# Six middle channel groups of two dense layers computed by seven block products in place of eight

## The diff under test

The six middle channel groups of each dense layer (512 outputs each, groups 1 to 6) are regrouped: a new group joins 256 columns of one old group with 256 columns of the next. The tokens (2 x 512), the input rows (2 x 2048) and the columns (2 x 256) are each cut in two, and the 2 x 2 by 2 x 2 block product is formed by seven block products ("sweeps") in place of eight, in the Winograd form of Strassen's scheme. A sweep is 4 token tiles x 16 products of 128 x 128 by 128 x 256. VectorE forms four sums of activations once per layer (S1 to S4, 128 x 8192 each, in four instructions each) and, for each group, four differences of weights (T1 to T4, two instructions of 128 x 2048 each). Five of the ring's pairs of slots hold a group's blocks and one is loaded ahead, each pair being reloaded when its last sweep is done. ScalarE saves three partial results per tile row from PSUM to SBUF (SVA, SVB), and VectorE adds them to the quarters of the output (128 x 256), takes their statistics, and leaves them in a small buffer (SPL), from which SyncE stores them to DRAM. The sums S1 to S4 stand in the memory that held the layer's outputs, so the outputs of groups 0 to 6 stay in DRAM until the last group, when each token tile's 3584 columns are brought back. The first and the last channel group go as before, but the first group's outputs are stored to DRAM as well. The residual of the last token tile is also kept in DRAM in the second layer.

The diff, cut to its core:

```diff
+SWEEPS = ("M2", "M1", "P5", "P3", "P6", "P7", "P4")
+S_PLACE = {"S1": 0, "S4": 8192, "S2": 16384, "S3": 24576}
+GROUP_UNITS = ("B21", "B11", "B12", "B22")
+def pair_of(G, role):
+    base = {"B11": 1, "T": 3, "B21": (0, 5)[G % 2], "B12": (2, 4)[G % 2], "B22": (4, 2)[G % 2]}[role]
+    return (base + 2 * (G // NG)) % 6
...
+def group_columns(G):
+    g = G % NG
+    return 512 * (1 + 2 * (g // 2)) + 256 * (g % 2)
...
+    def spill_first(self, e, layer, hf):
+        e.dma_start(out=AP(self.u_h[layer].tensor, 4 * hf * 128 * 3584, [[3584, 128], [128 * 3584, 4], [1, 512]]),
+                    in_=AP(self.SP0, 2048 * hf, [[4096, 128], [512, 4], [1, 512]])).then_inc(self.l_first[hf], 16)
+    def spill_quarter(self, e, G, q):
+        hf, col = (0, 0, 1, 1)[q], group_columns(G) + (0, 512, 512, 0)[q]
+        if q == 3:
+            e.wait_ge(self.s_c21, 4 * G + 4)
+        else:
+            e.wait_ge(self.s_co, 12 * G + 4 * q + 4)
+        e.dma_start(out=AP(self.u_h[G // NG].tensor, 4 * hf * 128 * 3584 + col, [[3584, 128], [128 * 3584, 4], [1, 256]]),
+                    in_=AP(self.SPL, 1024 * q, [[4096, 128], [256, 4], [1, 256]])).then_inc(self.l_sp[q], 16)
+    def bring_back(self, e, layer, t):
+        if t in (0, 4):
+            e.wait_ge(self.l_first[t // 4], 16 * (layer + 1))
+            for q in ((0, 1), (2, 3))[t // 4]:
+                e.wait_ge(self.l_sp[q], 16 * NG * (layer + 1))
+        if t % 2 == 0:
+            e.wait_ge(self.s_sw, 28 * (NG * (layer + 1) - 1) + (12, 16, 20, 24)[t // 2])
+        e.dma_start(out=(self.FU if layer else self.AU)[:, 4096 * t:4096 * t + 3584], in_=self.u_h[layer][t]).then_inc(self.l_back[t], 16)
...
+    def pool_group(self, e, G):
+        if G % NG >= 2:
+            e.wait_ge(self.s_sw, 28 * (G - 1))
+            self.pool_pair(e, group_unit(G, "B21", 0))
+        e.wait_ge(self.s_sw, 28 * (G - 1) + 8)
+        e.wait_ge(self.s_t, 8 * (G - 1) + 2)
+        self.pool_pair(e, group_unit(G, "B11", 0))
+        e.wait_ge(self.s_sw, 28 * (G - 1) + 16)
+        e.wait_ge(self.s_t, 8 * (G - 1) + 6)
+        self.pool_pair(e, group_unit(G, "B12", 0))
+        e.wait_ge(self.s_sw, 28 * (G - 1) + 24)
+        self.pool_pair(e, group_unit(G, "B22", 0))
...
+    def pe_sweep(self, e, G, s):
+        layer, g, what = G // NG, G % NG, SWEEPS[s]
+        A = self.X3T if layer else self.AT
+        role = {"M2": "B21", "M1": "B11", "P5": "T", "P3": "B22", "P6": "T", "P7": "B12", "P4": "B21"}[what]
+        named = {"P5": "S1", "P3": "S4", "P6": "S2", "P7": "S3"}.get(what)
+        if what == "P5":
+            e.wait_ge(self.s_t, 8 * G + 2)
+            if g == 0:
+                e.wait_ge(self.s_s, 16 * layer + 4)
+        if what == "P3" and g == 0:
+            e.wait_ge(self.s_s, 16 * layer + 12)
+        if what == "P6":
+            e.wait_ge(self.s_t, 8 * G + 6)
+        if what == "P7":
+            e.wait_ge(self.s_t, 8 * G + 4)
+            if g == 0:
+                e.wait_ge(self.s_s, 16 * layer + 16)
+        if what == "P4":
+            e.wait_ge(self.s_t, 8 * G + 8)
+        for i in range(4):
+            b = self.bank_b(G, i) if what in ("M2", "P5", "P3") else self.bank_a(G, i)
+            if what in ("M2", "M1") and g == 0:
+                e.wait_ge(self.s_fu if layer else self.s_ev, i + 1 if what == "M2" else i + 5)
+            elif what == "M2":
+                e.wait_ge(self.s_save, 12 * (G - 1) + 8 + i + 1)
+            elif what == "M1":
+                e.wait_ge(self.s_c21, 4 * (G - 1) + i + 1)
+            elif what == "P5":
+                e.wait_ge(self.s_save, 12 * G + i + 1)
+            elif what == "P3":
+                e.wait_ge(self.s_save, 12 * G + 4 + i + 1)
+            elif what == "P6":
+                e.wait_ge(self.s_co, 12 * G + i + 1)
+            elif what == "P7":
+                e.wait_ge(self.s_co, 12 * G + 4 + i + 1)
+            else:
+                e.wait_ge(self.s_co, 12 * G + 8 + i + 1)
+            for j in range(16):
+                if i == 0 and j % 8 == 0 and what in ("M2", "M1", "P3"):
+                    n = group_unit(G, role, j // 8)
+                    e.wait_ge(self.l_slot[slot_of(n)], VALUES[n])
+                if named is not None:
+                    lhs = self.s_src(named, j, i)
+                else:
+                    lhs = self.a_src(A, 0 if what == "M1" else 1, 1 if what == "P4" else 0, j, i)
+                col = 4096 * pair_of(G, role) + 256 * j
+                ins = e.matmul(out=self.bk(b, 0, 256), lhsT=lhs, rhs=self.RING[:, col:col + 256],
+                               start=(what in ("M2", "M1", "P5") and j == 0), stop=(j == 15), skip_group_check=True)
+            if layer and what in ("M2", "P3", "P7", "P4"):
+                if what == "M2" and i == 0:
+                    e.wait_ge(self.l_bt[1 - G % 2], 32 * (g // 2 + 1))
+                if what == "P4" and i == 0:
+                    e.wait_ge(self.s_e, g + 1)
+                t = i if what in ("M2", "P3") else 4 + i
+                rhs = self.BTE[:] if what == "P4" else self.bt_of(G)[:, 0:256] if what == "M2" else self.bt_of(G)[:, 256:512]
+                ins = e.matmul(out=self.bk(b, 0, 256), lhsT=self.HWT[:, 128 * t:128 * (t + 1)], rhs=rhs, start=False, stop=True,
+                               skip_group_check=True)
+            ins.then_inc(self.s_sw, 1)
...
                     ins = self.pe_dense(e, t, u, og, self.AT, 64, TB[t], start=(u == 0), stop=(u == 7))
                     if t == 7 or (og == 0 and u < 7 and t == 6):
                         ins.then_inc(self.s_unit, 1)
                     elif u == 7:
                         ins.then_inc(self.s_wo, 1)
+        for G in range(NG):
+            for s in range(7):
+                self.pe_sweep(e, G, s)
         for t in range(8):
...
+        e.wait_ge(self.s_hwt, 2)
+        for G in range(NG, 2 * NG):
+            for s in range(7):
+                self.pe_sweep(e, G, s)
         for t in range(8):
             b = 4 + t % 2
...
+    def act_group(self, e, G):
+        layer, g = G // NG, G % NG
+        for i in range(4):
+            e.wait_ge(self.s_sw, 28 * G + i + 1)
+            if G > 0:
+                e.wait_ge(self.s_co, 12 * (G - 1) + 4 + i + 1)
+            if G == NG and i >= 2:
+                e.wait_ge(self.s_fu, 8)
+            e.activation(out=self.SVA[:, 256 * i:256 * (i + 1)], in_=self.bk(self.bank_b(G, i), 0, 256), func=AF.Copy).then_inc(self.s_save, 1)
+        for i in range(4):
+            e.wait_ge(self.s_sw, 28 * G + 8 + i + 1)
+            if g == 0:
+                e.wait_ge(self.l_first[1], 16 * (layer + 1))
+                e.wait_ge(self.s_bn3 if layer else self.s_bn, 8)
+            else:
+                e.wait_ge(self.s_co, 12 * (G - 1) + 8 + i + 1)
+            e.activation(out=self.SVB[:, 256 * i:256 * (i + 1)], in_=self.bk(self.bank_b(G, i), 0, 256), func=AF.Copy).then_inc(self.s_save, 1)
+        for i in range(4):
+            e.wait_ge(self.s_sw, 28 * G + 12 + i + 1)
+            e.wait_ge(self.s_co, 12 * G + i + 1)
+            e.activation(out=self.SVA[:, 256 * i:256 * (i + 1)], in_=self.bk(self.bank_b(G, i), 0, 256), func=AF.Copy).then_inc(self.s_save, 1)
+        if layer == 0:
+            for i in range(4):
+                e.wait_ge(self.s_sw, 28 * G + 24 + i + 1)
+                if g > 0:
+                    e.wait_ge(self.l_sp[3], 16 * g)
+                    e.wait_ge(self.s_bn, 8 + 16 * g)
+                e.activation(out=self.spill_place(3, i), in_=self.bk(self.bank_a(G, i), 0, 256), func=AF.Copy).then_inc(self.s_c21, 1)
...
+    def dve_s(self, e, layer, name):
+        A = self.X3T if layer else self.AT
+        base = 16 * layer
+        if name == "S2":
+            e.wait_ge(self.s_s, base + 4)
+        if name == "S4":
+            e.wait_ge(self.s_s, base + 8)
+        for c in range(4):
+            if name == "S1":
+                x, y, op = self.a_chunk(A, 0, 1, c), self.a_chunk(A, 1, 1, c), ALU.add
+            elif name == "S2":
+                x, y, op = self.s_chunk("S1", c), self.a_chunk(A, 0, 0, c), ALU.subtract
+            elif name == "S4":
+                x, y, op = self.a_chunk(A, 1, 0, c), self.s_chunk("S2", c), ALU.subtract
+            else:
+                x, y, op = self.a_chunk(A, 0, 0, c), self.a_chunk(A, 0, 1, c), ALU.subtract
+            e.tensor_tensor(out=self.s_chunk(name, c), in0=x, in1=y, op=op).then_inc(self.s_s, 1)
+    def dve_t(self, e, G, name):
+        g = G % NG
+        for k in range(2):
+            T, B11, B12, B21, B22 = (self.pair_half(G, r, k) for r in ("T", "B11", "B12", "B21", "B22"))
+            if name == "T1":
+                if k == 0:
+                    if g > 0:
+                        e.wait_ge(self.s_sw, 28 * (G - 1) + 20)
+                        e.wait_ge(self.s_t, 8 * G)
+                    else:
+                        e.wait_ge(self.s_unit, unit_done(67 if G == 0 else 131))
+                for r in ("B11", "B12"):
```

(156 more changed lines are left out.)

263 lines of the change are left out of this document (188 added, 75 removed).

## The computation

```python
def attn(h):                                   # h: (4, 2048, 4096)
    q = (h @ Wq.T).reshape(b, s, 32, 128).transpose(0, 2, 1, 3)
    kc, vc = h @ Wk_down.T, h @ Wv_down.T      # 8 heads of 32 each, concatenated
    k_cmp, v_cmp = jnp.split(lat, 2, axis=-1)  # lat: kc and vc side by side, per head
    k, v = k_cmp @ Wk_up.T, v_cmp @ Wv_up.T    # 8 heads of 128, each used by 4 query heads
    scores = where(causal, q @ k.T / sqrt(128), -1e9)
    return (softmax(scores) @ v) @ Wo.T        # Wo: 4096 x 4096

def ffn(x):
    probs = softmax(x @ W_router.T)            # 8 experts, best 2, weights normalised
    h = einsum('nd,erd->ner', x, A)            # rank 16
    expert_out = einsum('ner,eor->no', h * combine[:, :, None], B) * 2
    return x @ W_base.T + b_base + expert_out  # W_base: 4096 x 4096

x = x + layernorm(attn(layernorm(x)))
x = x + layernorm(ffn(layernorm(x)))
```

## Where the time went without the edit

| | before |
|---|---|
| median of the timed runs | 1880.7 us |
| the profiled execution, its own time | 1879.03 us |
| its span on the slowest core (cores 1874.0 to 1877.5 us) | 1877.5 us |
| granted TensorE clock, mean of a core | 0.995 to 0.997 |
| TensorE busy with matmuls | 1833.3 us, 98% |
| VectorE busy | 623.2 us, 33% |
| ScalarE busy | 690.4 us, 37% |
| chain that ended last, by engine | PE 94%, DMA 3% |
| DMA, mean over the span | 91 GB/s |

### Its profile

How to read it: one execution, slowest core, us unless ns; L and a number is a source line. 1 busy time by engine, 2 the same in 40 slices (tenths; PEclk the granted TensorE clock), 3 DMA queues, 4 the chain that set the end, 5 groups by cost and what they waited for, 6 DMA issues and landing times.

```text
span 1877.5 us, 31550 instructions; the slowest of 8 cores (1874.0 to 1877.5 us)
## 1 busy us (share of the span) xinstructions
PE 1833.3 (98%) x11208; PEld 928.5 (49%) x11208; DVE 623.2 (33%) x1406; ACT 690.4 (37%) x1027; POOL 137.3 (7%) x269
## 2 busy tenths in 40 slices
PE   6999999999999999999999999999999999999996
PEld 2444455555555555555544444444565444444453
DVE  0597633333333333333211011111863022221067
ACT  2453566666666666666610011111671000000034
POOL 2100100000000000000010000000011101010000
PEclk9999999999999999999999999999999999999998
DMA  9995173333333343333294444453697554554426
GB/s 153 169 154 89 29 119 58 60 57 57 57 67 60 60 67 59 57 58 57 37 168 79 79 76 75 75 79 79 203 181 112 78 84 75 83 76 76 62 113 247
DMA packets 82502, 169.99 MB, mean 91 GB/s; under 512 B 41136, under 2 KB 43824, under 8 KB 82352
## 3 DMA queue, kind: packets, MB, share of 16 engines
q0 software_dynamic: 37008, 125.91, 42.3%
q1 hardware_dynamic: 9504, 33.66, 5.3%
q10 hardware_dynamic: 35840, 8.40, 2.8%
HBM read 268.66 MB, written 16.78 MB: 152 GB/s over the span
## 4 chain that ended last, share of the span: by engine, by line
PE 94%; DMA 3%; ACTq 1%; issue 1%; ACT 1%; POOL 0%; DVE 0%; DVEq 0%; POOLq 0%
PE ps L537 46%; PE ps L395 23%; PE ps L480 7%; PE ps L457 7%; PE ps L349 5%; DMA XO<-xt 3%; ACTq L763 1%; PE ps L496 1%; PE ps L599 1%; PE ps L556 1%; PE ps L432 1%; PE ps L615 1%; PE ps L424 1%; PE ps L627 1%; PE ps L407 1%
## 5 line engine op out<-in xcount | busy, mean ns | idle before, releaser
L395 PE MATMUL ps<-XO,RING 128*128 128x512 bf16 x2048 | 540.4, 379 | 0.0
L790 ACT ACTIVATE PRB<-ps,ST 128x512 bf16<-128x512 f32 (+2 forms) x640 | 408.6, 643 | 255.1 <-PE ps L457 235.0
L537 PE MATMUL ps<-RING,X3T 128*128 128x512 bf16 x2048 | 457.1, 379 | 0.0
L537 PE MATMUL ps<-RING,AT 128*128 128x512 bf16 x1964 | 427.8, 379 | 0.3 <-issue 0.3
L537 PEld LDWEIGHTS ps<-RING,X3T 128*128 128x128 bf16 x2048 | 198.8, 98 | 233.5
L537 PEld LDWEIGHTS ps<-RING,AT 128*128 128x128 bf16 x1964 | 191.0, 98 | 226.6 <-issue 0.4
L395 PEld LDWEIGHTS ps<-XO,RING 128*128 128x128 bf16 x2048 | 193.0, 98 | 155.8 <-issue 7.6
L480 PEld LDWEIGHTS ps<-KV,PRB 128*128 128x128 bf16 x2304 | 183.1, 98 | 149.3 <-issue 0.4
L480 PE MATMUL ps<-KV,PRB 128*128 128x129 bf16 x2304 | 235.9, 221 | 0.3 <-DVE ON L1063 0.3
L457 PE MATMUL ps<-QT,KV 128*128 128x512 bf16 (+3 forms) x768 | 229.3, 326 | 5.6 <-ACT PRB L790 4.7
L817 ACT ACTIVATE AU<-ps 128x512 bf16<-128x512 f32 x64 | 38.2, 597 | 346.8 <-PE ps L537 346.8
(11 more groups left out here) (144 smaller groups left out, 1096.5 us busy)
## 6 DMA issues: line engine op xcount, KB each, us to landing
RING<-wq POOLq DMA_DIRECT2D x64, 512.0 KB, 6.0
RING<-wo POOLq DMA_DIRECT2D x64, 512.0 KB, 5.7
RING<-wb POOLq DMA_DIRECT2D x64, 512.0 KB, 5.6
out<-OUT SPq DMA_DIRECT2D x17, 512.0 KB, 3.3
XT<-xt POOLq DMA_DIRECT2D x16, 512.0 KB, 24.4
STG<-xq SPq DMA_DIRECT2D x16, 512.0 KB, 6.3
XQR<-xq SPq DMA_DIRECT2D x16, 512.0 KB, 5.3
XO<-xt POOLq DMA_DIRECT2D x15, 512.0 KB, 24.9
```

What stands on the lines that cost most here:

```text
L395: ins = e.matmul(out=self.bk(banks[half]), lhsT=self.RING[:, col:col + 128], rhs=self.XO[:, 16384 * half + 512 * ic:16384 * half + 512 * ( ...
L537: ins = e.matmul(out=self.bk(b), lhsT=A[:, a:a + 128], rhs=self.RING[:, off + 512 * c:off + 512 * (c + 1)], start=(start and c == 0), stop ...
L790: e.activation(out=self.PRB[:, pb:pb + tot], in_=self.bk(J % 2, 0, tot), func=AF.Exp, bias=self.st(24 + h % 3), scale=ISQ).then_inc(self.s ...
```

## On the chip

The edit saved 2.6% of the run time.

The kernel after takes 1830.0 us (median) where the kernel before, timed beside it, took 1879.4 us: a ratio of 0.974, 95% interval 0.973 to 0.975, 49 us less.

What follows compares the result with a forecast made beforehand. The prediction took TensorE to bound both dense layers and summed 1880.7 - 76 + 5 + 3 = 1813 us, 8 times in 10 between 1799 and 1842 us.

Steps and rivals of the forecast that it cites:

- 76 us for the eighth product saved: Middle groups of both dense layers: twelve groups each save 6.3 us of TensorE time, 76 us in all.
- 5 us for a stall on VectorE: Start of second layer: about 33 us of VectorE work against 28 us of sweeps, a stall of about 5 us.
- 3 us for the return from DRAM: Last group of each layer: 7.3 MB returns beside residual loads or output stores, asked for early; 3 us allowed.
- a line through products of 136 and 512 columns: TensorE's products: 59.1 ns at 136 columns and 215.8 ns at 512 give 109.1 ns for 256, weight loads hidden.
- VectorE's work lies off the path: New groups: VectorE's differences, additions and statistics take 20 to 28 us in a group of 49, mostly off the path.
- a forecast of 33: Start of second layer: about 33 us of VectorE work, including activation sums, evictions and the sixth product's operand.
- the forecast's counter-case: TensorE waits some 10 us in each of twelve groups, DRAM returns stall both layer ends 10 us each: about 1945 us; slower 0.05.

## Looking back

### Why the prediction held its range and missed its sum

The forecast was 1813 us, from 1799 to 1842, and faster by over 2%: the time before, 76 us for the eighth product saved, 5 us for a stall on VectorE, 3 us for the return from DRAM. The kernel takes 1830 us, 17 above the forecast. The main cause of the gain is the saved product, as forecast. Two costs that the sum left out or sized too small, some 13 and 8 us, make up the miss; the range held because it was wide, and because a stall that was put 4 us too high happened to make up for part of them, which is luck.

- **The saving was sized right.** The cost of a product of 256 columns, drawn as a line through products of 136 and 512 columns, was 109.1 ns; the new groups show 109.2 ns, and a group 48.9 us in place of 55.2. The Trainium skill ("TensorE: Matmul & The Clock Gate", section "Wait — 56ns, not 53.3ns?") gives N / 2.4 GHz plus about 2.5 ns from start to start at the upper clock, by which an estimate for 256 columns is 109.2 ns; the trace agrees. The groups run at a granted clock of 1.00, the level of 2.4 GHz. With an eighth product put back into each group and all the rest of the change kept, the kernel took 1909.6 us, 80 more: the saved product is the whole gain, and without it the change would lose 31 us.
- **VectorE's work lies off the path, as said.** No wait stands between the sweeps of the first layer. Its work in a group, put at 20 to 28 us (the terms given add to 26 at most), is 20.8 us in the first layer's groups and 31.7 us in the second layer's, against 48.9 and 51.2 us of group: a pass of 256 elements takes 0.42 to 0.49 us, more than half of the 0.69 of 512. The stall at the start of the second layer was put at 5 us and is 1.3 us on core 1. VectorE's operand did come 32 us after the first sweep began, against a forecast of 33; but the sweeps before it took 31 us, not 28, since four low-rank products with a wait of 1.95 us for their bias, and four more, stand among them.
- **The step that failed is the 3 us for the return from DRAM.** The stretch in which it happens, the last channel group of the first layer up to the router's first product, grew from 67.4 us to between 76.0 and 83.3 us, by 15.9 on the slowest core. The forecast asked whether a tile's return is issued early enough, and it is; it did not add up the bytes of the stretch. 24.65 MB go through in 83 us, at 297 GB/s with the DMA engines busy all the time (a share of 1.00), where 13.19 MB went through before. So the loads in the queue are late, and it is the residual's chunks, 19.1 us from issue to landing in place of 4.5, that VectorE waits for, and TensorE behind it. With 7.2 MB of the return left out (and the places rewritten by VectorE) the chunks landed in 6.6 to 8.3 us on the same core, the stretch took 68.9 to 74.7 us on the eight cores, and the kernel 1818.3 us: bytes are the main cause of the loss here, for 9.4 of 15.9 us on that core. What is left goes with a late start: where the first tile's residual loads were issued 1.3 us after the group's first product (four cores), VectorE waited for them 0 to 1.2 us and the stretch took 68.9 to 70.3; where they were issued 4.0 to 4.8 us after it (three cores), VectorE waited 4.4 to 5.6 us and the stretch took 73.6 to 74.7. That this start is the cause of the rest no run shows: with the queue reordered in favour of the first tile and all bytes kept, the wait only moved to the third tile. At the second layer's end, where outputs come back as well, the stretch on core 1 did not grow (83.3 us, 83.6 before); the forecast's counter-case had 10 us at each end.
- **A second cost was not in the sum at all.** The low-rank matrix and bias of the second layer's first group used to be loaded far ahead. Their new place in SBUF is free only after the last residual sum, and the load is then queued by GpSimd behind eight weight units of 512 KB. From 1362 to 1402 us this queue alone keeps the DMA engines busy (packets, MB, share of 16 engines; then KB, us to landing):

```profile
q0 software_dynamic: 1846, 5.91, 90.5%
...
BT<-bb POOLq DMA_DIRECT2D x1, 128.0 KB, 32.2
```

  TensorE waited 4.9 us and then ran slower for some us: the stretch from the router's first product to the middle groups cost 8.1 us. With the load put ahead of the last four units this wait was gone on all cores and the kernel took 1823.3 us, 7 less. The Trainium skill ("DMA: Bandwidth & Descriptors", section "Two DMAs through the same engine are not ordered") says that descriptors of one queue on one DMA engine start in order; the trace agrees, in that on the same core the load landed 23.7 us after its issue in place of 32.2, with 2 MB fewer ahead of it.

The main cause of the measured 49 us is thus the eighth product saved, 76 us, of which 27 were lost again. On core 1, whose span fell by 46.9 us, 16 were lost in the first layer's last group, mainly through the DMA engines full of returned bytes, 8 through the late bias load, 3.6 in the second layer's groups, mostly the waits of 1.95 and 1.3 us in its first, and 2 ahead of the first middle group.

### What to carry to other kernels

When intermediate results are parked in DRAM, add up the bytes of the stretch in which they come back, with all that is loaded there already, and divide by a rate that the trace shows at a full DMA share; a return issued early enough still delays the loads that share the engines with it. When a buffer moves to a place that comes free later, look at what then stands ahead of its load in the queue. And a product of half the width took half as long here, with its weight loads hidden: a line through two widths in the trace of before was enough to tell.

### What the runs showed of the hardware

After a wait, TensorE paid again. Windows of core 1 (length in us, then busy us of PE, PEld, DVE, ACT and POOL, then granted clock, DMA share, GB/s):

```profile
1284.90:1289.30 4.40, 0.26 (x3) 0.07 (x2) 1.23 (x1) 0.00 (x0) 2.12 (x4) 1.00 0.95 285
1289.30:1293.10 3.80, 3.80 (x16) 1.70 (x17) 2.28 (x2) 0.00 (x0) 0.00 (x0) 0.55 1.00 276
```

Idle for 4.1 us at a granted clock still shown as 1.00, it ran the next 3.8 us at 0.55, near the lower level of 1.2 GHz: eight products of 512 columns took 3.3 us in place of 1.7.

After longer waits some cores lost more. In two runs with single waits of 7 to 11 us in the first layer's last group (one with its queue of loads reordered, one with the return from DRAM cut short and zeros written by GpSimd in its place) two to four cores of one die ran at a lower clock afterwards. In the run with the zeros, core 1 and core 5, both of which had waited 11.2 us, from 1350 to 1440 us:

```profile
1350.00:1440.00 90.00, 88.73 (x596) 50.65 (x594) 39.68 (x94) 38.63 (x63) 9.72 (x17) 0.81 0.67 118
```

```profile
1350.00:1440.00 90.00, 87.13 (x662) 53.08 (x660) 43.24 (x97) 33.71 (x58) 12.57 (x21) 0.98 0.78 134
```

Core 1 ran at 0.81, between the two levels, and ended at 1842.8 us, core 5 at 0.98, close to the upper level, and ended at 1821.1. That the wait brings this about is not shown, and its length does not decide it: in the run with the zeros all eight cores of the profiled execution waited 11.2 us, and in each of four executions one pair of one die fell (cores 0 and 1 in two of them, 2 and 3 in the other two); in the run with the reordered queue, the four cores of the other die waited 7.4 to 9.3 us and kept a mean clock of 0.99. Why it is one pair and not the others is open.

And in the same run GpSimd held VectorE up for a chain of its own instructions: a scaling of 128 x 4096 bf16 took 13.29 us beside eight writes of zeros of some 3 us each (23.83 us in all), and 1.35 us alone. The Trainium skill ("SBUF — State Buffer", section "Who interferes with whom") says that the two engines share a port pair as an exclusive lock, held for the whole instruction. The run agrees in that VectorE was held while GpSimd wrote; but VectorE did not get in at the end of the write that it met, the fourth by their mean length: it got in after the last, four writes later.
